# A cross-network tower on one core: the end of the head in rounded passes in place of fp32 products

**Profiler page.** One profiled execution on the slowest core, in us unless ns is written; L12 is line 12 of the kernel. 1 busy time (PEld: TensorE's weight loads), 2 busy tenths in 40 slices (PEclk: granted clock), 3 DMA queues, 4 the chain that ended last, 5 costly groups with the idle time before them and its releaser, 6 DMA issues.

```text
span 653.4 us, 13286 instructions
## 1 busy us (share of the span) xinstructions
PE 637.5 (98%) x2664; PEld 486.3 (74%) x2664; DVE 555.8 (85%) x1407; ACT 541.4 (83%) x1899; POOL 380.0 (58%) x340
## 2 busy tenths in 40 slices
PE   6988999999999999999999999999999999999998
PEld 6766677777777777777777777777777777786673
DVE  2876899989889889898899988989889889898982
ACT  2767588998989989889898898998989989898851
POOL 6755586666655666656568565666655656333530
PEclk9999899999999999999999999999999999999999
DMA  6045223021130221302303123032130320201100
GB/s 227 12 106 167 47 97 101 12 93 49 54 98 11 91 73 32 96 12 90 99 7 96 31 72 99 12 91 59 44 98 11 91 82 23 94 5 64 69 0 0
DMA packets 29833, 42.76 MB, mean 65 GB/s; under 512 B 16791, under 2 KB 25500, under 8 KB 27345
## 3 DMA queue, kind: packets, MB, share of 16 engines
q1 hardware_dynamic: 24019, 41.18, 19.8%
q0 software_dynamic: 5664, 1.36, 2.3%
q10 hardware_dynamic: 130, 0.00, 0.0%
HBM read 39.24 MB, written 1.91 MB: 63 GB/s over the span
## 4 chain that ended last, share of the span: by engine, by line
PE 91%; DMA 3%; DVE 2%; ACT 2%; issue 1%; POOL 0%; SPq 0%; DVEq 0%; ACTq 0%; POOLq 0%
PE y_ps L927 21%; PE y_ps L928 21%; PE y_ps L929 21%; PE x_ps L913 14%; PE s_ps L939 5%; DMA x_shifted<-x_scratch 2%; PE y_ps L1064 1%; PE y_ps L1066 1%; PE y_ps L1065 1%; PE y_ps L1082 1%; ACT prod L587 1%; DMA S<-in_table,rows_sb 1%; PE y_ps L1071 1%; PE x_ps L1012 1%; DVE s_lo L875 1%
## 5 line engine op out<-in xcount | busy, mean ns | idle before, releaser
L587 ACT ACTIVATE prod<-y_ps,x_rows 128x128 f32<-128x128 f32 x1216 | 338.4, 391 | 48.9 <-PE y_ps L929 41.4
L927 PE MATMUL y_ps<-w_hi,x_hi 128*128 128x512 f32 (+1 forms) x640 | 309.1, 483 | 1.4 <-ACT x_hi L560 0.7
L479 POOL TENSOR_TENSOR acc_g<-acc_g,prod 128x512 f32<-128x512 f32 x126 | 171.5, 1361 | 173.8 <-ACT prod L587 172.5
L928 PE MATMUL y_ps<-w_lo,x_hi 128*128 128x512 f32 (+1 forms) x640 | 249.9, 391 | 0.0
L929 PE MATMUL y_ps<-w_hi,x_lo 128*128 128x512 f32 (+1 forms) x640 | 249.6, 390 | 0.0
L765 DVE SCALAR_TENSOR_TENSOR acc_v<-y_ps,x_rows,acc_v 128x128 f32<-128x128 f32 x768 | 215.0, 341 | 4.5 <-PE y_ps L929 2.1
L469 POOL DMA_INDIRECT gathered<-in_table,rows_now x168 | 179.8, 1070 | 55.1 <-issue 39.4
L772 DVE TENSOR_TENSOR acc_v<-acc_v,prod 128x512 f32<-128x512 f32 (+1 forms) x192 | 135.3, 705 | 55.1 <-ACT prod L587 54.6
L927 PEld LDWEIGHTS y_ps<-w_hi,x_hi 128*128 128x128 f32 x640 | 120.7, 189 | 44.5 <-DVE acc_v L765 0.9
L928 PEld LDWEIGHTS y_ps<-w_lo,x_hi 128*128 128x128 f32 x640 | 120.9, 189 | 40.1 <-issue 0.3
L929 PEld LDWEIGHTS y_ps<-w_hi,x_lo 128*128 128x128 f32 x640 | 120.4, 188 | 25.6
(11 more groups left out here) (95 smaller groups left out, 298.0 us busy)
## 6 DMA issues: line engine op xcount, KB each, us to landing
x_shifted<-x_scratch SPq DMA_DIRECT2D x20, 1228.5 KB
x_rep<-x_scratch SPq DMA_DIRECT2D x21, 175.5 KB
x_diag<-x_rows SPq DMA_DIRECT2D x176, 7.5 KB
gathered<-in_table,rows_now POOLq DMA_INDIRECT x168
S<-in_w SPq DMA_DIRECT2D x6, 416.0 KB, 6.6
w_raw<-in_w SPq DMA_DIRECT2D x1, 1344.0 KB, 7.3
x_scratch<-gathered SPq DMA_DIRECT2D x21, 58.5 KB
wt_sb<-in_wt SPq DMA_DIRECT2D x1, 768.0 KB
```

The costliest lines, as they stand in the source:

```text
L479: nc.gpsimd.tensor_tensor(acc_g[:, tp, 0:width], acc_g[:, tp, 0:width], prod[:, SLOT[c], 0:width], ALU.add).then_inc(g_op, 1)
L587: last = nc.scalar.activation(into[:, i * CROSS:(i + 1) * CROSS], y_bank(c)[:, i * CROSS:(i + 1) * CROSS], ACT.Copy, scale=x0_rows[:, par, ...
L927: mm(y, hi, w1_hi[:, w], start=True, stop=False)
L928: mm(y, hi, w1_lo[:, w], start=False, stop=False)
```

**Old kernel.**

| what | value |
|---|---|
| median of 3 executions | 654.61 us (652.97 to 656.0) |
| the profiled execution | 655.29 us, its span 653.4 us |
| TensorE busy | 637.5 us, 98% of the span |
| VectorE, ScalarE, GpSimd busy | 85%, 83%, 58% |
| chain that ended last | TensorE 91% |
| granted TensorE clock, mean | 0.997 |

**Task.**

```python
# e: 39 embedding rows of 16 for each of 512 samples; CROSS = 128, three cross layers
for W in (f0, f1, f2):
    z = einsum('bfd,bgd->bfgd', x0, xk).reshape(b, f * g, d)
    cur = einsum('bpd,pm->bmd', z, W); outs.append(cur); xk = cur
z = concatenate(outs, axis=1).sum(-1)              # r0, r1, r2: 3 x 128 per sample
h = concatenate([z, dense_ctx], axis=1)            # 400 wide
h = maximum(h @ W_top1 + b_top1, 0)                # layer one, 512 wide
h = maximum(h @ W_top2 + b_top2, 0)                # layer two, 256 wide
y = h @ W_top3                                     # layer three, 1 wide
```

**Modification.** The products with r2 in layer one and all of layer two become three rounded passes each. r2, h1 and the two weights are split into a rounded high part (written by ScalarE) and a rounded rest (VectorE), in places of `s_lo` whose fields have been used. The weights are split behind the last split of a field. For h1, ScalarE now writes all four high parts with bias and ReLU, and VectorE makes the whole h1 and then subtracts the high part. Layer two goes through the passes with the high parts of h1 first, for all four k, and through the passes with its rests last, bank by bank. Layer three is not changed.

```diff
--- before.py
+++ after.py
@@ -197,7 +197,7 @@
         acc_g = sb("acc_g", [P, 2, YF * CROSS], f32)
         x2 = sb("x2", [P, 2, CROSS], f32)
         r0 = sb("r0", [P, BATCH], f32)
-        r2 = sb("r2", [P, BATCH], f32)
+        y_row = sb("y_row", [P, BATCH], f32)
         with ExitStack() as until_rounded:
             S = until_rounded.enter_context(nc.sbuf_tensor("S", [P, FCOLS, BATCH], f32))
         s_lo = sb("s_lo", [P, FCOLS, BATCH], f32r)
@@ -225,7 +225,15 @@
 
         h1 = prod[:, 0:HIDDEN1 // P, :]
         h2 = acc_v
-        y_sb = r2[0:1, :]
+        free, cols = W2_WHOLE, HIDDEN1 // P * HIDDEN2 // BATCH
+        wt2_hi, wt2_lo = [s_lo[:, free + i * cols:free + (i + 1) * cols, :].rearrange(
+            "p f b -> p (f b)").rearrange("p (k m) -> p k m", m=HIDDEN2) for i in range(2)]
+        wt1_hi, wt1_lo = [s_lo[:, free + 2 * cols + i, :] for i in range(2)]
+        r2_hi, r2_lo = [s_lo[:, free + 2 * cols + 2 + i, :] for i in range(2)]
+        h1_hi, h1_lo = [s_lo[:, free + 2 * cols + 4 + i * HIDDEN1 // P:
+                             free + 2 * cols + 4 + (i + 1) * HIDDEN1 // P, :] for i in range(2)]
+        LAYER_FIELDS = 2 * cols + 2
+        y_sb = y_row[0:1, :]
 
         y_ps = [ps(f"y_ps{i}") for i in range(Y_BANKS)]
         rows_ps = ps("rows_ps")
@@ -285,9 +293,12 @@
         w2_hi_ready, w2_lo_ready = sem("w2_hi_ready"), sem("w2_lo_ready")
         s_used = sem("s_used")
         context_rounded, context_ready = sem("context_rounded"), sem("context_ready")
-        r2_made, r2_ready = sem("r2_made"), sem("r2_ready")
+        r2_made = sem("r2_made")
+        r2_hi_ready, r2_lo_ready = sem("r2_hi_ready"), sem("r2_lo_ready")
+        wt_hi_ready, wt_lo_ready = sem("wt_hi_ready"), sem("wt_lo_ready")
         h1_made, h2_made, y_made = sem("h1_made"), sem("h2_made"), sem("y_made")
-        h1_ready = [sem("h1_by_scalar"), sem("h1_by_vector")]
+        h1_whole = sem("h1_whole")
+        h1_hi_ready, h1_lo_ready = sem("h1_hi_ready"), sem("h1_lo_ready")
         h2_ready = [sem("h2_by_scalar"), sem("h2_by_vector")]
         y_ready, out_written = sem("y_ready"), sem("out_written")
 
@@ -663,10 +674,15 @@
 
 
             act.wait_ge(mlp_loaded, MLP_LOADS * 16)
-            for m in range(0, HIDDEN1 // P, 2):
+            act.wait_ge(s_used, LAYER_FIELDS)
+            nc.scalar.activation(wt2_hi, wt2_sb[:, :, :], ACT.Copy).then_inc(wt_hi_ready, 1)
+            nc.scalar.activation(wt1_hi, wt1_sb[:, 2, :], ACT.Copy).then_inc(wt_hi_ready, 1)
+            act.wait_ge(r2_made, 1)
+            nc.scalar.activation(r2_hi, r2_ps[:, :], ACT.Copy).then_inc(r2_hi_ready, 1)
+            for m in range(HIDDEN1 // P):
                 act.wait_ge(h1_made, m + 1)
-                nc.scalar.activation(h1[:, m, :], h_ps[m][:, :], ACT.Relu,
-                                     bias=bt1_sb[:, m:m + 1]).then_inc(h1_ready[0], 1)
+                nc.scalar.activation(h1_hi[:, m, :], h_ps[m][:, :], ACT.Relu,
+                                     bias=bt1_sb[:, m:m + 1]).then_inc(h1_hi_ready, 1)
             act.wait_ge(h2_made, 1)
             nc.scalar.activation(h2[:, 0, :], h2_ps[0][:, :], ACT.Relu,
                                  bias=bt2_sb[:, 0:1]).then_inc(h2_ready[0], 1)
@@ -876,13 +892,23 @@
                                         ALU.subtract).then_inc(s_lo_ready, 1)
 
 
-            dve.wait_ge(r2_made, 1)
-            nc.vector.tensor_copy(r2[:, :], r2_ps[:, :]).then_inc(r2_ready, 1)
+            dve.wait_ge(wt_hi_ready, 1)
+            nc.vector.tensor_tensor(wt2_lo, wt2_sb[:, :, :], wt2_hi,
+                                    ALU.subtract).then_inc(wt_lo_ready, 1)
+            dve.wait_ge(wt_hi_ready, 2)
+            nc.vector.tensor_tensor(wt1_lo, wt1_sb[:, 2, :], wt1_hi,
+                                    ALU.subtract).then_inc(wt_lo_ready, 1)
+            dve.wait_ge(r2_hi_ready, 1)
+            nc.vector.tensor_tensor(r2_lo, r2_ps[:, :], r2_hi,
+                                    ALU.subtract).then_inc(r2_lo_ready, 1)
             dve.wait_ge(mlp_loaded, MLP_LOADS * 16)
-            for m in range(1, HIDDEN1 // P, 2):
-                dve.wait_ge(h1_made, m + 1)
+            for m in range(HIDDEN1 // P):
+                dve.wait_ge(h1_hi_ready, m + 1)
                 nc.vector.tensor_scalar(h1[:, m, :], h_ps[m][:, :], bt1_sb[:, m:m + 1], 0.0,
-                                        ALU.add, ALU.max).then_inc(h1_ready[1], 1)
+                                        ALU.add, ALU.max).then_inc(h1_whole, 1)
+                dve.wait_ge(h1_whole, m + 1)
+                nc.vector.tensor_tensor(h1_lo[:, m, :], h1[:, m, :], h1_hi[:, m, :],
+                                        ALU.subtract).then_inc(h1_lo_ready, 1)
             dve.wait_ge(h2_made, 2)
             nc.vector.tensor_scalar(h2[:, 1, :], h2_ps[1][:, :], bt2_sb[:, 1:2], 0.0,
                                     ALU.add, ALU.max).then_inc(h2_ready[1], 1)
@@ -1072,17 +1098,37 @@
                        start=False, stop=False)
             for m in range(R1_LATE, HIDDEN1 // P):
                 hidden_from_r1(m)
-            pe.wait_ge(r2_ready, 1)
-            for m in range(HIDDEN1 // P):
-                mm(h_ps[m][:, :], wt1_sb[:, 2, m * P:(m + 1) * P], r2[:, :],
-                   start=False, stop=True).then_inc(h1_made, 1)
+            def hidden_from_r2(m, rest):
+                if rest:
+                    mm(h_ps[m][:, :], wt1_hi[:, units_of(m)], r2_lo, start=False,
+                       stop=True).then_inc(h1_made, 1)
+                else:
+                    mm(h_ps[m][:, :], wt1_hi[:, units_of(m)], r2_hi, start=False, stop=False)
+                    mm(h_ps[m][:, :], wt1_lo[:, units_of(m)], r2_hi, start=False, stop=False)
+
+            pe.wait_ge(wt_lo_ready, 2)
+            pe.wait_ge(r2_hi_ready, 1)
+            hidden_from_r2(0, False)
+            hidden_from_r2(1, False)
+            pe.wait_ge(r2_lo_ready, 1)
+            hidden_from_r2(0, True)
+            hidden_from_r2(1, True)
+            for m in range(2, HIDDEN1 // P):
+                hidden_from_r2(m, False)
+                hidden_from_r2(m, True)
             for k in range(HIDDEN1 // P):
-                pe.wait_ge(h1_ready[k % 2], k // 2 + 1)
+                pe.wait_ge(h1_hi_ready, k + 1)
                 for m in range(HIDDEN2 // P):
-                    last = mm(h2_ps[m][:, :], wt2_sb[:, k, m * P:(m + 1) * P], h1[:, k, :],
-                              start=k == 0, stop=k == HIDDEN1 // P - 1)
-                    if k == HIDDEN1 // P - 1:
-                        last.then_inc(h2_made, 1)
+                    mm(h2_ps[m][:, :], wt2_hi[:, k, units_of(m)], h1_hi[:, k, :],
+                       start=k == 0, stop=False)
+                    mm(h2_ps[m][:, :], wt2_lo[:, k, units_of(m)], h1_hi[:, k, :],
+                       start=False, stop=False)
+            for m in range(HIDDEN2 // P):
+                for k in range(HIDDEN1 // P):
+                    pe.wait_ge(h1_lo_ready, k + 1)
+                    last = mm(h2_ps[m][:, :], wt2_hi[:, k, units_of(m)], h1_lo[:, k, :],
+                              start=False, stop=k == HIDDEN1 // P - 1)
+                last.then_inc(h2_made, 1)
             for m in range(HIDDEN2 // P):
                 pe.wait_ge(h2_ready[m], 1)
                 last = mm(s_ps[0:1, :], wt3_sb[:, m:m + 1], h2[:, m, :],
```

**Forecast.** TensorE alone was taken to set the end, with layer two's bound moving to VectorE after the change; of 1.9 us saved some 0.3 remain, so no measurable change: 654.3 us, range 652.7 to 656.0.

**After the run.** The edit hardly moved the run time (-0.34%).

| | kernel before | changed kernel |
|---|---|---|
| median of 22 executions each | 654.41 us (651.29 to 657.76) | 651.92 us (648.79 to 655.0) |
| ratio | 1 | 0.9966 (95% interval 0.9951 to 0.998) |
| span of the profiled execution | 653.4 us | 649.3 us |
| mean granted TensorE clock of it | 0.997 | 1.000 |
| head: end of r2 to the copy of y | 651.10 - 637.22 = 13.88 us | 646.99 - 634.27 = 12.72 us |

The last row is read from the timelines: the head begins where r2 is taken from PSUM (the copy in the earlier trace rows before, ScalarE's rounding after) and ends where VectorE begins to copy y. It is 1.16 us shorter. The other part of the 4.1 us between the two spans lies ahead of the head, in code that the change doesn't touch.

A forecast was written before the change was run, and what follows sets the result against it.

The forecast's parts named there:

- the range: Whole kernel: 652.7 to 656.0 us around 654.3, mostly the spread between executions; chance of within 0.5% was 0.94.
- TensorE's saving: Layers one and two: three rounded passes cost about 0.70 us against 0.86, so twelve products save about 1.9 us.
- the new bound: Layer two: the bound moves to VectorE, done near 647.5 us, while TensorE finishes its high-part passes by 645.5 and waits.
- the splits come in time: Before layer one: weights' rests made by about 636.9 us, r2 split by about 638.8, before TensorE wants them at 638.90.
- the price of VectorE's pair: Layer two, h1: 0.75 + 0.81 us and about 0.1 of handing over for each of four m, 6.6 us in series.
- handing over: Layer two, VectorE's work for h1: about 0.1 us added for each of four m.

**Why the prediction of no change missed the time.**

The forecast was 654.3 us, 652.7 to 656.0, with 0.3 us gained. The first series measured 651.92 us, ratio 0.9966 (0.9951 to 0.998), below that range and clear of no difference. A second series of the changed kernel measured 653.26 us, ratio 0.9995 (0.9973 to 1.0017): within the range, and not clear of no difference.

- **Main cause.** What the change gains lies in the head, and that is about half of the 2.5 us between the first medians. The head of the program, from the end of r2 to the copy of y, takes 12.72 us in place of 13.88, 1.16 us less; in a second trace of each kernel it took 12.71 and 13.88. TensorE has less to do, since three rounded passes take some 0.69 us where a whole fp32 product takes 0.86. With layer one alone in rounded passes the head took 13.19 us, so 0.69 us come from layer one and 0.47 from layer two.
- **Right: TensorE's saving and the new bound.** The forecast said that twelve products would save 1.9 us of TensorE's work, and that some 1.6 us of it would be lost in layer two, because VectorE makes four pairs of operations for h1 in series. The chain shows this bound: eight VectorE operations from 637.95 to 643.60 us, and TensorE idle for 0.65 us until they end. With each subtraction doubled the chain grew by 0.60 us for each. With two of the eight operations given to ScalarE, TensorE's wait was gone and the head took 11.79 us, 2.09 us less than before. So the saving was about as forecast and the loss smaller, 0.93 us.
- **Right: the splits come in time.** The rests of the weights were to be ready before TensorE wants them; they were, at 633.16 us, while TensorE's first rounded pass for layer one started at 635.39. VectorE's chain was to start 3.7 us behind the end of r2 (640.9 against 637.22); it started 637.95 - 634.27 = 3.68 us behind it.
- **Wrong, the step that failed: the price of VectorE's pair.** The forecast took 0.75 + 0.81 us and 0.1 for handing over, 6.6 us for four. Measured: a pair every 1.39 us and 5.65 us from the first start to the last end. The 0.95 us less accounts for the difference between the forecast's 0.3 and the measured 1.16; 0.48 of it are the four subtractions at 0.69 us in place of 0.81, the rest is mostly the handing over. The 0.81 was the mean of 24 subtractions of the fields' splits in the kernel before (19.47 us / 24), and that mean mixes two kinds. The statistics of this instruction in the kernel before (duration ns min/median/max), and of GpSimd's in the same stretch:

```profile
L875 DVE TENSOR_TENSOR s_lo<-S,s_hi x33: 675/679/1534, 605.4 to 633.7; 128x512 fp32r<-128x512 f32 x33
L523 POOL TENSOR_TENSOR w_lo<-w_raw,w_hi x11: 1018/1221/1471, 605.8 to 629.5; 128x384 fp32r<-128x384 f32 x11
```

  The median is 679 ns and the longest 1534. Eleven of the 33 are long, 1.17 to 1.53 us, and each of these eleven ends 0.55 us behind the end of one of GpSimd's eleven subtractions; the other 22 take 0.68 to 0.69. The last long one, 1483 ns, begins at 629.88 us, inside GpSimd's last subtraction (629.54 to 630.81 us); after that, with GpSimd idle, all take about 680. In the head GpSimd has nothing to do, and the subtraction took 692 ns, so the median was near the price and the mean wasn't. The handing over was no cost of its own either: the subtraction starts 0.03 us behind the end of the ReLU, and the next ReLU 0.08 us before the subtraction's end.
  The Trainium skill says in "VectorE: DVE Perf Modes" (section "The TRN2 errata") that an fp32 addition of two tensors takes (N + 151) / 0.96 ns, measured as 691 for N = 512; the trace's subtraction agrees with 692. In "SBUF — State Buffer" (section "SBUF: two separate sides") it says that a VectorE operation with two SBUF inputs and a GpSimd operation that reads SBUF use a shared pair of ports that the one that starts first holds for its whole length, while the other is blocked; the eleven long subtractions that end behind GpSimd's agree with that.
- **Wrong: the range.** It came from three executions of the kernel before, 653 to 656 us. Executions of one kernel lie some 6 to 8 us apart, and the time goes with the granted clock, which TensorE loses in some executions in the first 110 us: at a mean clock of 1.000 the kernel before takes 652.40 us, at 0.995 656.16.
- **The rest of the 2.5 us between the first medians.** Some 1 us goes with the clock: the changed kernel's first 22 executions had a mean clock of 0.9982, those of the kernel before that have one on record 0.9969. With the changed kernel run again the clock was 0.9972 beside 0.9973 and the ratio 0.9995 (0.9973 to 1.0017). So that part did not return. That it was chance fits this, but no run shows why one execution waits and another doesn't. Over all executions of both kernels the gain is 1.88 us (standard error 0.35); with the clock in the comparison it is 1.31 (0.24), of which the head explains 1.16. The traces differ ahead of the head too, by 0.7 to 3.0 us in the start of r2, all of it from the first 106 us, and no run shows why.

**What to carry to other kernels.**

Price an operation by its median where its neighbours will be idle, not by a mean that was taken beside another engine's work; minimum, median and maximum of the group show at once whether two kinds are mixed. When a change shortens TensorE's part by splitting operands elsewhere, count the new operations per step of the chain: two of VectorE's for each group of h1 took back 0.93 us of the 2.09 that the passes saved, and giving two of the eight to an idle ScalarE brought that back. For a gain of a few tenths of a per cent, compare the changed stretch in the traces, which here repeated to 0.01 us in two traces of each kernel, before the medians: that of the changed kernel moved by 1.3 us between two series.

**What the runs showed of the hardware.**

A wait of TensorE can cost more than its length, but its length alone didn't decide that. In the head with the doubled subtractions TensorE stood still for 1.27 and 1.49 us with one pass between; behind that the granted clock was 0.50, and five passes took 2.50 us instead of 1.45. A wait of 3.41 us in the first 70 us of the kernel before was followed by the same fall to 0.50, while one of 3.42 us at the same place in the second trace of the changed kernel was followed by a clock of 1.00, as was the 0.65 us wait of the changed kernel's head.

VectorE's subtraction of two operands in SBUF took 0.68 us with GpSimd idle and up to 1.53 us beside GpSimd's: all eleven long ones ended 0.55 us behind the end of a subtraction of GpSimd.
